# A decoder layer with routed experts: the order in which the experts run is worked out from their token counts

## What was changed

The least of one tile an expert is gone. A new function ranks the experts by their token counts (ties by number), gives those with tokens a turn, largest, smallest, second largest, second smallest and so on, and puts those without tokens behind; it writes the expert of each turn and the two waits of its loads for SyncE. The list is laid out by turn, SyncE loads the expert that a register names, and the loads of the first two turns move from shared tiles 2 and 3 to tiles 11 and 12. The loads of turns 2 to 15 are unrolled instead of a loop of two. Experts without tokens are still loaded, but not split.

```diff
-        NLOW, NPLACE = 31, 37
+        NLOW, NPLACE = 50, 56
+        FIRST_LOAD = MERGED + 3
...
-            def expert(e, par):
-
-                sp.wait_ge(s_wlo, 2 * (e + 1))
-                apart(sp)
-                sp.wait_ge(s_wup, 32 * (e + SH))
+            def expert(q, par):
+
+                if q == 0:
+                    sp.wait_ge(s_who, 1)
+                e = sp.value_load(who_i[0:1, q:q + 1], min_val=0, max_val=E - 1)
+                downs = sp.value_load(who_i[0:1, E + q:E + q + 1], min_val=1, max_val=E + SH)
+                ups = sp.value_load(who_i[0:1, 2 * E + q:2 * E + q + 1], min_val=2, max_val=2 * (E + SH))
+                sp.wait_ge(s_wlo, ups)
+                sp.wait_ge(s_wup, 32 * (q + SH))
...
-                if isinstance(n, int) and 2 <= n < 4:
-                    expert(n - 2, par)
+                if isinstance(n, int) and FIRST_LOAD <= n < FIRST_LOAD + 2:
+                    expert(n - FIRST_LOAD, n - FIRST_LOAD)
...
-            with sp.Fori(1, E // 2) as e2:
-                for par in range(2):
-                    expert(2 * e2 + par, par)
+            for q in range(2, E):
+                expert(q, q % 2)
...
+            sp.wait_ge(s_wup, 32 * (E + SH))
+            sp.wait_ge(s_wdown, 32 * (E + SH))
             sp.wait_ge(s_out, 16 * (NT // FG))
...
+            def order():
+
+                cnt = offs[:, NT, :]
+                inner = lambda t: t.rearrange("p (o e) -> p o e", o=1).to_broadcast([P, E, E])
+                outer = lambda t: t.rearrange("p (e o) -> p e o", o=1).to_broadcast([P, E, E])
+                same = wa[:, 0:E * E].rearrange("p (e k) -> p e k", e=E)
+                more = wb_[:, 0:E * E].rearrange("p (e k) -> p e k", e=E)
+                link(dve.tensor_tensor(same, inner(cnt), outer(cnt), ALU.is_equal))
+                link(dve.tensor_tensor(same, same, tri16[:, :, :], ALU.mult))
+                link(dve.tensor_tensor(more, inner(cnt), outer(cnt), ALU.is_gt))
+                link(dve.tensor_tensor(same, same, more, ALU.add))
+                link(dve.tensor_reduce(bysize[:, :], same, AX.X, ALU.add))
+                link(dve.tensor_scalar(turn[:, :], cnt, 0.0, None, ALU.is_gt))
+                link(dve.tensor_reduce(live[:, 0:1], turn[:, :], AX.X, ALU.add))
+                link(dve.tensor_scalar(live[:, 1:2], live[:, 0:1], 2.0, -1.0, ALU.mult, ALU.add))
+                link(dve.tensor_scalar(live[:, 2:3], live[:, 0:1], float(SH), None, ALU.add))
+
+                link(dve.tensor_scalar(turn[:, :], bysize[:, :], -2.0, live[:, 1:2], ALU.mult, ALU.add))
+                link(dve.scalar_tensor_tensor(out=turn[:, :], in0=bysize[:, :], scalar=2.0, in1=turn[:, :], op0=ALU.mult, op1=ALU.min))
+                link(dve.scalar_tensor_tensor(out=bysize[:, :], in0=bysize[:, :], scalar=live[:, 0:1], in1=bysize[:, :],
+                                              op0=ALU.is_ge, op1=ALU.mult))
+                link(dve.tensor_tensor(turn[:, :], turn[:, :], bysize[:, :], ALU.max))
+
+                link(dve.tensor_tensor(same, outer(turn[:, :]), inner(turn[:, :]), ALU.is_gt))
+                link(dve.tensor_tensor(more, inner(turn[:, :]), jrow[:, 0:E, :].to_broadcast([P, E, E]), ALU.is_equal))
+                link(dve.tensor_tensor(more, more, inner(jrow[:, 0:E, 0]), ALU.mult))
+                link(dve.tensor_reduce(who_f[:, 0:E], more, AX.X, ALU.add))
+                link(dve.tensor_scalar(who_f[:, E:2 * E], jrow[:, 0:E, 0], 1.0, live[:, 2:3], ALU.add, ALU.min))
+                link(dve.tensor_scalar(who_f[:, 2 * E:3 * E], who_f[:, E:2 * E], 2.0, None, ALU.mult))
+                dve.tensor_copy(who_i[:, :], who_f[0:1, :]).then_inc(s_who, 1)
...
                 link(dve.tensor_reduce(ntile[:, :], pv, AX.X, ALU.add))
-                link(dve.tensor_scalar(ntile[:, :], ntile[:, :], 1.0, None, ALU.max))
+                link(dve.tensor_reduce(total_f[:, :], ntile[:, :], AX.X, ALU.add))
+                order()
...
-                                       tri16[:, :, :], ALU.mult))
+                                       pe2, ALU.mult))
...
-                link(dve.tensor_scalar(need_f[:, :], need_f[:, :], float(E - 1), float(SH + 1), ALU.min, ALU.add))
+                link(dve.tensor_scalar(need_f[:, :], need_f[:, :], float(SH + 1), live[:, 2:3], ALU.add, ALU.min))
...
-                link(dve.scalar_tensor_tensor(out=first_f[:, :], in0=need_f[:, :], scalar=float(E + SH), in1=first_f[:, :],
+                link(dve.scalar_tensor_tensor(out=first_f[:, :], in0=need_f[:, :], scalar=live[:, 2:3], in1=first_f[:, :],
...
-                link(dve.tensor_tensor(run_f[:, 0:NG], jrow[:, GSTART:RT:GROUP, 0], tend[:, E - 1:E].to_broadcast([P, NG]),
+                link(dve.tensor_tensor(run_f[:, 0:NG], jrow[:, GSTART:RT:GROUP, 0], total_f[:, :].to_broadcast([P, NG]),
```

More of the change, by code:

```diff
@@ L460, in decoder_layer @@
         first_f = se("first_f", [P, RT])
+        bysize = se("bysize", [P, E])
+        turn = se("turn", [P, E])
+        live = se("live", [P, 3])
+        total_f = se("total_f", [P, 1])
+        who_f = se("who_f", [P, 3 * E])
+        who_i = se("who_i", [1, 3 * E], I32)
         stW = ctx.enter_context(ExitStack())
@@ L480, in decoder_layer @@
         s_slotT = sem("s_slotT")
+        s_who = sem("s_who")
         s_oha = sem("s_oha")
@@ L618, in load_x @@
                 sp.dma_start(xg[:, n % 3, :], xn_v[:, n]).then_inc(s_xs[n % 3], 16)
-            def expert(e, par):
-                sp.wait_ge(s_wlo, 2 * (e + 1))
-                apart(sp)
-                sp.wait_ge(s_wup, 32 * (e + SH))
+            def expert(q, par):
[6 more added lines that the diff above has]
+                sp.wait_ge(s_wup, 32 * (q + SH))
                 apart(sp)
                 weights(sp, s_wup, [(w1_r[:, par], w1_v[:, bass.ds(e, 1)]), (w3_r[:, par], w3_v[:, bass.ds(e, 1)])])
-                sp.wait_ge(s_w2lo, e + 1)
-                apart(sp)
-                sp.wait_ge(s_wdown, 32 * (e + SH))
+                sp.wait_ge(s_w2lo, downs)
+                sp.wait_ge(s_wdown, 32 * (q + SH))
                 apart(sp)
```

## The computation

```python
scores = sigmoid(xf @ gate_w.T); original_scores = scores
scores = scores + expert_bias
sg = scores.reshape(T, G, E // G)                      # T 2048, E 16, G 4
_, gidx = top_k(sg.max(axis=-1), 2)
masked = ...                                           # -inf outside the two groups
_, idx = top_k(masked, 4)
w = take_along_axis(original_scores, idx, axis=1); w = w / sum(w)
h = silu(einsum('td,edh->teh', xf, w1)) * einsum('td,edh->teh', xf, w3)   # width 352
y = einsum('teh,ehd,te->td', h, w2, cw)
z = silu(xf @ sw1) * (xf @ sw3) @ sw2
return layernorm(x + y + z)
```

## The kernel as it stood

| what | value |
|---|---|
| the profiled execution's own time | 1438.92 us |
| its span | 1437.2 us |
| PE, DVE, ACT, POOL busy in the span | 92%, 60%, 31%, 28% |
| routed tiles run (the product with the list's weights, line 1459) | 75 |
| additions to DRAM (line 861) | 74 |
| first and last gate activation of the routed tiles but the 75th | 891.92 and 1396.10 us |
| routed tiles of experts 0 to 15, by the splits of weights between the gates (the last may hold a spare one) | 15, 8, 16, 5, 5, 1, 1, 5, 1, 1, 1, 1, 6, 1, 1, 6 |
| stage that places the tokens on VectorE (lines 1344 to 1353) | 774.09 to 777.20 us |
| PE idle before the transposes of hg behind that stage (778.74 us), and behind the next one (787.48 us) | none, 1.83 us |
| time of the twelve psUA matmuls that follow each | 2.19 us, 3.49 us |

### Profiler output for the unedited kernel

How to read it: one execution, slowest core, us unless ns; L and a number is a source line. 1 busy time by engine, 2 the same in 40 slices (tenths; PEclk the granted TensorE clock), 3 DMA queues, 4 the chain that set the end, 5 groups by cost and what they waited for, 6 DMA issues and landing times.

```text
span 1437.2 us, 24171 instructions
## 1 busy us (share of the span) xinstructions
PE 1318.4 (92%) x7367; PEld 984.6 (69%) x7375; DVE 868.4 (60%) x1455; ACT 440.0 (31%) x651; POOL 405.1 (28%) x496
## 2 busy tenths in 40 slices
PE   7998899979999899969998998999999999999991
PEld 3554455434554445458888887999999999888891
DVE  2442777578776877697766776334343344766534
ACT  1123144411542144423220003223232233554423
POOL 1022002400150014200101671434443443443542
PEclk9897999999999999989999999999999999999996
DMA  8351335206321433422210010745463465868447
GB/s 287 99 129 45 115 91 147 76 28 177 90 74 58 145 91 89 157 68 90 99 65 30 30 38 31 205 85 133 81 145 76 77 145 137 243 177 270 89 75 257
DMA packets 89664, 163.26 MB, mean 114 GB/s; under 512 B 8544, under 2 KB 29536, under 8 KB 89520
## 3 DMA queue, kind: packets, MB, share of 16 engines
q1 hardware_dynamic: 72640, 121.83, 27.2%
q0 software_dynamic: 16896, 39.86, 14.1%
HBM read 112.64 MB, written 49.02 MB: 112 GB/s over the span
## 4 chain that ended last, share of the span: by engine, by line
PE 67%; DVE 13%; issue 9%; DMA 6%; ACT 3%; POOL 1%; SPq 1%; DVEq 1%; ACTq 0%; POOLq 0%
PE psR L1153 12%; PE psUA L1053 11%; PE psUB L1053 11%; PE psY L1060 8%; PE psR L1060 4%; PE psOT L1274 4%; PE psR L1243 4%; PE psST L1257 3%; DMA sx_d<-yg,dst_i 2%; PE psTX L1036 2%; PE psTH L1069 2%; DMA room<-in_L_ffn_w_dram 2%; PE psR L1167 1%; DVE nm L1652 1%; DVE xs L1568 1%
## 5 line engine op out<-in xcount | busy, mean ns | idle before, releaser
L1053 PE MATMUL psUA<-w_s,xgT 128*128 (+1 forms) x1284 | 237.5, 334 | 10.8 <-DVE xgT L1450 4.1
L1053 PE MATMUL psUB<-w_s,xgT 128*128 (+1 forms) x1284 | 225.1, 324 | 0.0
L1053 PEld LDWEIGHTS psUA<-w_s,xgT 128*128 128x128 f32 x1284 | 208.2, 191 | 17.0 <-issue 7.1
L1053 PEld LDWEIGHTS psUB<-w_s,xgT 128*128 128x128 f32 x1284 | 211.0, 190 | 0.0
L861 POOL DMA_INDIRECT sx_d<-yg,dst_i x74 | 122.1, 1649 | 272.2 <-ACT yg L943 203.7
L905 ACT ACTIVATE silg<-psUA 128x352 f32<-128x352 f32 x107 | 49.6, 464 | 394.5 <-PE psUB L1053 394.5
L1060 PE MATMUL psY<-w_s,hgT 128*128 (+3 forms) x621 | 162.6, 406 | 0.0
L822 POOL TENSOR_SCALAR_AFFINE_SELECT pT<-pT 128x128 f32<-128x128 f32 (+1 forms) x192 | 61.7, 338 | 307.3 <-ACT pT L983 307.1
L1459 DVE SCALAR_TENSOR_TENSOR hg<-silg,cws,psUB 128x352 f32<-128x352 f32 x75 | 43.4, 579 | 170.0 <-ACT silg L905 170.0
L1652 DVE TENSOR_REDUCE nm<-psR 128x1 f32<-128x128 f32 (+3 forms) x256 | 113.3, 485 | 44.6 <-PE psR L1245 40.6
L1060 PEld LDWEIGHTS psY<-w_s,hgT 128*128 128x128 f32 (+1 forms) x621 | 113.8, 191 | 22.0
(11 more groups left out here) (229 smaller groups left out, 1920.6 us busy)
## 6 DMA issues: line engine op xcount, KB each, us to landing
room<-in_L_ffn_w_dram SPq DMA_DIRECT2D x32, 704.0 KB, 6.3
scr_d<-qhl SPq DMA_DIRECT2D x32, 512.0 KB, 3.7
qst<-scr_d SPq DMA_DIRECT2D x48, 256.0 KB, 4.0
kst<-scr_d SPq DMA_DIRECT2D x48, 256.0 KB, 6.1
room<-in_L_ffn_w_dram SPq DMA_DIRECT2D x16, 512.0 KB, 6.0
xt<-in_x_dram SPq DMA_DIRECT2D x4, 1024.0 KB, 7.5
xr<-in_x_dram SPq DMA_DIRECT2D x4, 1024.0 KB, 5.0
breg<-in_fside_BxS2xS_dram SPq DMA_DIRECT2D x4, 1024.0 KB, 8.2
```

Source lines behind the costliest of these rows:

```text
L1053: mm = pe.matmul(t[:, 0:F], xgT[:, par, a_, c * P:(c + 1) * P], w[:, buf, b_, c, :], start=(c == 0 and n == 0), stop=(c == C - 1 and n == ...
```

## Measured

Faster: a run takes 0.74% less time than it did.

The changed kernel took 1427.91 us, the median of seven runs (1422.6 to 1428.82), against 1439.32 us for the kernel before in seven runs beside it (1434.82 to 1440.94). The ratio is 0.9926, 95% interval 0.9908 to 0.9944: on 1439.32 us that is 10.7 us less, between 8.1 and 13.2.

What follows compares the result with a forecast made beforehand. TensorE was taken to bound the routed tiles. 1440.6 - 13.5 (tiles) - 6.5 (order) + 6.5 (VectorE's chain and slower matmuls) gave about 1427, and with the chance of a second pair 1424 us, range 1404 to 1440.

Steps and rivals of the forecast that it cites:

- Tiles: Routed tiles: dropping the least of one tile an expert removes two or three empty tiles, mostly one pair, 13.5 us.
- Order: Routed tiles: a large expert between two small ones returns 6 to 7 us of about 10 lost to splits in runs.
- VectorE's chain: Stage placing the tokens: some nineteen more VectorE operations ahead of hg, 6.3 us long, some 5 us of it showing.
- one to two more for the slower matmuls: Stage placing the tokens: TensorE's matmuls after the idle time run slower, 1 to 2 us, within the 6.5 us cost.
- a chance of a second pair: Routed tiles: four dropped tiles would save 27 us; this chance moved the forecast from about 1427 to 1424 us.
- the likeliest case: Whole kernel: 1440.6 less 13.5 for tiles, less 6.5 for order, plus 6.5 for VectorE's chain, about 1427 us.

## Afterwards

### Why the time came out inside the range, and which step was wrong

The main cause: two experts have no tokens. Without their tiles the list is 72 instead of 74, and 73 tiles run instead of 75. A plain tile, one in which no weights are split, takes 6.73 us, so two are 13.5 us. With the empty experts' tiles put back and all else of the change left in, the kernel took 1442.2 us, 0.43% more than before; without them 0.74% less. The drop is thus worth 1.17% or about 16.8 us (13.3 to 20.3 by the two intervals), and it is the only part that gains.

Tiles: two or three empty experts were expected, which through the pairs under a flag would save one pair, 13.5 us. It was two, and one pair. This step was right, but the number of empty experts was a guess that held, as no row of the trace before shows the counts. It may have missed a smaller part: an empty expert also has its weights split, which can hold up a neighbour. The 16.8 us are 3.3 more than two tiles, which is no more than the interval leaves open. In the traces, the time lost between the gate activations of the tiles beyond plain distances goes the same way by differing amounts: in the order of numbers it is 9.8 us without the two against 10.4 and 14.3 in two traces with them, in alternation 11.7 against 13.4.

Order: "With a large expert between two small ones I expect 6 to 7 of them back" was wrong; nothing came back. With the empty experts dropped and the others run by number, the kernel took 0.9926 of the time before, the ratio of the whole change, and the intervals leave room for some 4 us between the two. The prediction blamed one-tile experts that stand in a row. What counts is two splits of weights in tiles that follow each other, and a one-tile expert makes such a pair behind itself whatever comes next, unless that is the last turn, which splits nothing: its tile splits for the next turn, and the next expert's first tile splits for the turn after. VectorE then makes three of the splits' subtractions in a row, 4.83 us, with hg, the gated product that TensorE transposes next, behind them, and TensorE idles. Alternating turned the runs of one-tile experts (10.4 us lost before beyond plain distances) into six pairs of about 2.0 us each (11.7 lost). With the split moved to the second tile of each expert that has one, nothing else about the order or the loads changed, 7.5 us went (2.8 to 12.1), and the loss fell to 4.3 us. The later load of the first experts cost nothing that the traces show: from hg behind the token counts to the first routed tile it took 124.77 us, and 124.90 in the kernel before with the order worked out but unused and the loads left where they were.

VectorE's chain, the operations that work out the order: forecast 6.3 us long and 6.5 on the path. It is 6.4 us long; alone, computed and left unused, it made the kernel 6.2 us slower (3.7 to 8.6). The traces give 4.7 of it up to the third routed tile, and 4.6 for the whole change: 4.5 by the last gate of the shared experts, of which 3.75 are idle time of TensorE ahead of two transposes of hg, then 0.9 back at the first routed tile and 1.0 lost again in the next two. The "one to two more for the slower matmuls" did not arise where it was put: a group as slow (3.49 us) stood one stage later before. Slower matmuls came at the second routed tile instead, 5.86 us against 4.29 for two groups, within that 1.0.

The sum: -16.8 for the two empty experts, +6.2 for the chain and 0 for the order are -10.6 us; measured were -10.7. The two terms come from the runs with the experts put back and with the chain alone, and the sum closes because those two kernels took the same 0.43% more than before; splitting the first term into 13.5 for the tiles and 3.3 for the rest is not measured. The forecast of 1424 us was 3.9 too low: 6 to 7 us of return that never came and a chance of a second pair counted in, against 3.3 us not seen and a kernel before that took 1.3 us less beside these runs. That the likeliest case, about 1427, came so near the 1427.91 measured is luck: the 6.5 us of return that it counted and that never came were for the most part made up by those 3.3 and 1.3.

### What to carry to other kernels

Where work prepared for the next group sits in the first step of each group, a group of one step makes two preparations run back to back, and no order of the groups parts them, save where the next group is the last; move the preparation to a later step where there is one. Before an order is credited with idle time, write down which steps carry the extra work in the new order and count the neighbours. Look, too, for what stands behind new work on an engine that seems to have room: here 6.4 us of it on VectorE, ahead of an operation that TensorE waits for, cost 4.7 us by the traces and 6.2 (3.7 to 8.6) in the runs.

### What the runs showed of the hardware that was not expected

TensorE's clock after a short wait differs from one execution to the next. At the same place in the program, ahead of all that the change adds on TensorE and VectorE, after 1.9 us of idle time each, twelve psUA matmuls (the first product of a tile of the shared experts) took 3.50 us in the trace before and 2.19 in the trace after. The table by windows (start:end, length, then busy us and count of PE, PEld, DVE, ACT and POOL, the granted clock, the DMA share and GB/s), before:

```profile
757.30:760.60 3.30, 3.25 (x12) 3.25 (x13) 1.02 (x2) 0.00 (x0) 0.00 (x0) 0.58 0.00 0
```

and after:

```profile
755.30:757.40 2.10, 2.01 (x12) 2.01 (x13) 1.06 (x3) 0.00 (x0) 0.00 (x0) 1.00 0.00 0
```

The granted clock is 0.58, near the 1.2 GHz level, in one and the full 2.4 GHz in the other. In the other four kernels, one of which is the kernel before up to this place, the same twelve took 2.19 us after 1.90 to 1.92 us of idle time, so this part of the difference of the two spans, 1.5 us with the group behind it, is chance. The Trainium skill, page "TensorE: Matmul & The Clock Gate", section "What's actually happening", calls the count of slow matmuls at the start of a kernel "run-variable". These rows show a like spread in the middle of one.

At the second routed tile the lower clock came in every trace with a longer wait: after 1.57 us of idle time the psUA and psUB matmuls of the changed kernel took 2.94 and 2.92 us at a granted clock of 0.69, and psUA took 3.08 to 3.22 us after 1.64 to 1.71 us in the three other kernels with the longer chain that split weights there; before, after 1.20 us, the two took 2.19 and 2.10 at 1.00. The length of the wait does not settle it: behind a pair of splits psUA took 3.29 us after 1.25 us of idle time in the kernel with the unused order, and 2.20 us after 1.24 in the changed kernel.
